# Root product of a graph convolution's second pass moved into an edge stage, normalised rows kept transposed

## The diff under test

The fifth block leaves the projection: `acc` is filled with the bias alone, and the transposed rows are written over `xn` instead of into a ring. The first root product is then done in the second edge stage (`root`): ScalarE copies the tile's columns to `xT`, TensorE multiplies, VectorE adds to `acc`, in the steps 0, 3 and 6 after `root_start`. The second pass's root matrix gets a place of its own (`root2`). In the third stage `keys` reads the columns where they lie, and `outputs` copies them; the transposes, and the copies that led to them or from them, are left out there.

```diff
-        NBLK = (4, 5)
+        NBLK = (4, 4)
+        root2 = moe[:, 2560:3072].rearrange("p (k d) -> p k d", d=D)
+        def columns_of(t):
+            return xn[:, t, :].rearrange("p (k n) -> p k n", n=P)
+        def hx_columns(n, t):
+            return xT[:, t % 3] if n == 0 else columns_of(t)
 ... hx_pe
-                    if j < 4 and g > 0:
+                    if g > 0:
                         pe.wait_ge(s_he[j], g)
-                    elif j == 4: ...
-                        last = nc.tensor.matmul(pb[j][:, 0:width], xT[:, g % 3, k, :], wcat[:, k, 512 * j:512 * j + width],
+                        last = nc.tensor.matmul(pb[j][:, :], hx_columns(n, t)[:, k, :], wcat[:, k, 512 * j:512 * (j + 1)],
 ... hx_act
-                nc.scalar.activation(xT[:, g % 3, :, :], pb[6 + g % 2]...
+                nc.scalar.activation(hx_columns(n, t), pb[6 + g % 2]...
 ... hx_dve
-                        v.tensor_tensor(acc[:, t, :], pb[4][:, 0:D], bc[:, 3, :], ALU.add).then_inc(s_he[4], 1)
+                v.tensor_copy(acc[:, t, :], bc[:, 3, :]).then_inc(s_he[4], 1)
+        def root_start(j):
+            return 3 if j == 0 else DONE_AT[j - 1] + 3
+        def root_steps(c):
+            for j in range(T):
+                if 0 <= c - root_start(j) < 8:
+                    yield j, c - root_start(j)
 ... gather_pe
             def pass2(j, u):
+                    pe.wait_ge(s_rev, 2 * T + min(j + 2, T))
-                        ... wcat[:, k, R * D:]
+                        ... root2[:, k, :]
+            def root(j, u):
+                if u == 3:
+                    if j == 0:
+                        pe.wait_ge(s_wl, 16 * KC)
+                    pe.wait_ge(s_qxT, 2 * T + j + 1)
+                    pe.wait_ge(s_po, max(j - 1, 0))
+                    for k in range(KC):
+                        last = nc.tensor.matmul(pb[4][:, 0:D], xT[:, 3 + j % 2, k, :], wcat[:, k, R * D:],
+                                                start=(k == 0), stop=(k == KC - 1))
+                    last.then_inc(s_rmm, 1)
             def keys(i, u):
-                if i < T and u == 0: ...        # transposes of xn, and on ScalarE the copy to xT
-                        last = nc.tensor.matmul(pb[(3, 6)[i % 2]][:, :], xT[:, i % 3, k, :], wkv[:, k, 0:512],
+                        last = nc.tensor.matmul(pb[(3, 6)[i % 2]][:, :], columns_of(i)[:, k, :], wkv[:, k, 0:512],
             def outputs(i, u):
-                if u == 2: ...                  # transposes of a copy of xn
 ... gather_dve
+            def root(j, u):
+                if u == 6:
+                    dve.wait_ge(s_rmm, T + j + 1)
+                    dve.wait_ge(s_acc, CK + root_start(j) + u + 1)
+                    at = one(acc, ranked(nc.vector, j))
+                    v.tensor_tensor(at, at, pb[4][:, 0:D], ALU.add).then_inc(s_rev, 1)
+                    dve.wait_ge(s_rev, 2 * T + j + 1)
 ... gather_act
+            def root(j, u):
+                if u == 0:
+                    if j >= 2:
+                        act.wait_ge(s_rmm, T + j - 1)
+                    ac.activation(xT[:, 3 + j % 2, :, :], one(xn, ranked(nc.scalar, j))..., ACT.Copy).then_inc(s_qxT, 1)
             def pass2(j, u):
+                    act.wait_ge(s_rev, 2 * T + j + 1)
             def outputs(i, u):
-                if u == 0: ...                  # copy of xn to stage
-                if u == 3: ...                  # copy of the transposed rows from PSUM
+                if u == 1:
+                    ac.activation(xT[:, i % 3, :, :], one(xn, ranked(nc.scalar, i))..., ACT.Copy)
 ... SyncE
-            sp.wait_ge(s_he[4], T)
```

More of the change, by code:

```diff
@@ L276, in gps_block @@
         s_qst = sem("s_qst")
-        s_yst = sem("s_yst")
         s_hst = [sem(f"s_hst{j}") for j in range(2)]
@@ L312, in gps_block @@
         s_po = sem("s_po")
-        s_ytr = sem("s_ytr")
         s_yxT = sem("s_yxT")
@@ L330, in gps_block @@
         s_acc = sem("s_acc")
-        s_ktr = sem("s_ktr")
-        s_kxT = sem("s_kxT")
         s_kmm = sem("s_kmm")
@@ L444, in columns @@
                 act.wait_ge(s_ht, g + 1)
[L445 to L448, removed]
+                if n == 0 and t >= 3:
+                    act.wait_ge(s_hm, hx_blocks(0, t - 3) + NBLK[0])
+                nc.scalar.activation(hx_columns(n, t), pb[6 + g % 2][:, 0:KC * P].rearrange("p (k n) -> p k n", n=P),
                                      ACT.Copy).then_inc(s_hT, 1)
@@ L478, in hx_dve @@
                     dve.wait_ge(s_hm, hx_blocks(n, t) + j + 1)
[L479 to L482, removed]
-                        v.tensor_tensor(acc[:, t, :], pb[4][:, 0:D], bc[:, 3, :], ALU.add).then_inc(s_he[4], 1)
+                    v.tensor_copy(hst[:, (n * T + t) % 2, 2 * j:2 * j + 2, :],
+                                  pb[j][:, :].rearrange("p (a d) -> p a d", d=D)).then_inc(s_he[j], 1)
+                v.tensor_copy(acc[:, t, :], bc[:, 3, :]).then_inc(s_he[4], 1)
         groups = [range(0, 2)] + [range(a, min(a + 3, T)) for a in range(2, T, 3)]
@@ L524, in gnn_root_sp @@
             for k in range(KC):
-                sp.dma_start(wcat[:, k, R * D:], roots[n].rearrange("(k p) n -> k p n", p=128)[k]).then_inc(s_wl, 16)
+                sp.dma_start((wcat[:, k, R * D:], root2[:, k, :])[n], roots[n].rearrange("(k p) n -> k p n", p=128)[k]).then_inc(s_wl, 16)
         def mw1(n, z):
@@ L731, in pass2 @@
                     pe.wait_ge(s_po, j)
+                    pe.wait_ge(s_rev, 2 * T + min(j + 2, T))
                     for k in range(KC):
-                        last = nc.tensor.matmul(pb[4][:, 0:D], xT[:, j % 3, k, :], wcat[:, k, R * D:],
+                        last = nc.tensor.matmul(pb[4][:, 0:D], xT[:, j % 3, k, :], root2[:, k, :],
                                                 start=(k == 0), stop=(k == KC - 1))
                     last.then_inc(s_pm, 1)
-            def keys(i, u):
[L739 to L743, removed]
+            def root(j, u):
[8 more added lines that the diff above has]
+                    last.then_inc(s_rmm, 1)
+            def keys(i, u):
                 if i < T and u == 2:
-                    pe.wait_ge(s_kxT, i + 1)
                     if i == 0:
@@ L756, in keys @@
                     for k in range(KC):
-                        last = nc.tensor.matmul(pb[4][:, :], xT[:, i % 3, k, :], wkv[:, k, 512:1024],
+                        last = nc.tensor.matmul(pb[4][:, :], columns_of(i)[:, k, :], wkv[:, k, 512:1024],
                                                 start=(k == 0), stop=(k == KC - 1))
@@ L793, in outputs @@
             def outputs(i, u):
[L795 to L801, removed]
                 if u == 5:
@@ L916, in gather_pe @@
                 if n == 1:
+                    for j, u in root_steps(c):
+                        root(j, u)
                     for j, u in pass2_steps(c):
@@ L1325, in gather_act @@
             ac = nc.scalar
+            def root(j, u):
+                if u == 0:
+                    if j >= 2:
+                        act.wait_ge(s_rmm, T + j - 1)
+                    ac.activation(xT[:, 3 + j % 2, :, :], one(xn, ranked(nc.scalar, j)).rearrange("p (k n) -> p k n", n=P),
+                                  ACT.Copy).then_inc(s_qxT, 1)
             def pass2(j, u):
@@ L1350, in keys @@
             def keys(i, u):
[L1352 to L1357, removed]
                 if i < T and u == 3:
@@ L1373, in outputs @@
             def outputs(i, u):
[L1375 to L1379, removed]
+                if u == 1:
                     if i >= 3:
                         act.wait_ge(s_ymm, i - 2)
-                    ac.activation(xT[:, i % 3, :, :], pb[2][:, 0:KC * P].rearrange("p (k n) -> p k n", n=P), ACT.Copy)\
+                    ac.activation(xT[:, i % 3, :, :], one(xn, ranked(nc.scalar, i)).rearrange("p (k n) -> p k n", n=P), ACT.Copy)\
                         .then_inc(s_yxT, 1)
@@ L2208, in ahead @@
                     next(weights, None)
-            hx_dve(dve, 1, (1, 3, 4), ahead)
+            hx_dve(dve, 1, (1, 3), ahead)
             for j in (1, 3, 4):
```

## The computation

```python
xn = _layernorm(x)
# graph convolution of layer 2, two passes of:
W = einsum('rb,bio->rio', comp, basis)               # 8 relations
agg = segment_sum(x[src], seg, R * N) * inv_cnt      # mean for each relation and node
out = einsum('rni,rio->no', agg.reshape(R, N, D), W) + x @ root + bias
# pass 0 on xn, pass 1 on relu(of pass 0)
# mixer of layer 2, on the same xn
q, k, v = split(xn @ w_qkv); k, v = inst_norm(k), inst_norm(v)
mix = (q @ (k^T v) / n) @ w_out + b_out
x = x + out + mix
```

## The kernel as it stood

| what | us |
|---|---|
| median of 3 runs | 2917.0 |
| the profiled execution: time, span | 2918.54, 2916.1 |
| TensorE / VectorE / ScalarE / GpSimd busy, whole span | 2467.4 / 1598.1 / 767.2 / 1583.7 |
| projection of layer 2 | 1138 to 1339 |
| second edge stage | 1360 to 1889.7 |
| third edge stage | 1889.7 to 2425 |

### Profiler output for the unedited kernel

How to read it: one execution, slowest core, us unless ns; L and a number is a source line. 1 busy time by engine, 2 the same in 40 slices (tenths; PEclk the granted TensorE clock), 3 DMA queues, 4 the chain that set the end, 5 groups by cost and what they waited for, 6 DMA issues and landing times.

```text
span 2916.1 us, 39808 instructions
## 1 busy us (share of the span) xinstructions
PE 2467.4 (85%) x9684; PEld 1618.8 (56%) x9684; DVE 1598.1 (55%) x4910; ACT 767.2 (26%) x2309; POOL 1583.7 (54%) x1662
## 2 busy tenths in 40 slices
PE   7999688678866998997889888888888884999994
PEld 3344355445535885444555555555555553888883
DVE  7755565767755424634666766567776665111113
ACT  3599322222313222210111111111111112332331
POOL 1377677777753541003777777577777771222220
PEclk9999899887877999998999989899999986999997
DMA  5311233334434776434555555433333443665565
GB/s 197 129 59 68 77 105 105 98 111 119 120 108 155 235 236 198 173 130 170 173 188 172 183 176 188 142 105 106 105 106 115 122 119 106 206 221 203 200 216 181
DMA packets 210658, 432.23 MB, mean 148 GB/s; under 512 B 39760, under 2 KB 129678, under 8 KB 201006
## 3 DMA queue, kind: packets, MB, share of 16 engines
q1 hardware_dynamic: 131528, 234.19, 23.4%
q0 software_dynamic: 75440, 192.81, 21.9%
q10 hardware_dynamic: 3510, 3.20, 0.3%
HBM read 326.29 MB, written 103.77 MB: 147 GB/s over the span
## 4 chain that ended last, share of the span: by engine, by line
PE 41%; DMA 11%; DVE 3%; issue 3%; POOL 2%; DVEq 1%; ACT 0%; SPq 0%; POOLq 0%; ACTq 0%
DMA Gf<-hx_d,gid 9%; PE pb L692 9%; PE pb L982 7%; PE pb L423 7%; PE pb L969 7%; PE pb L725 6%; POOL Gf L626 2%; PE pb L751 1%; PE pb L757 1%; DVE xc L1098 1%; DMA hst<-y_d 1%; PE pb L809 1%; DVE oh L1068 1%; PE pb L764 0%; PE pb L955 0%
## 5 line engine op out<-in xcount | busy, mean ns | idle before, releaser
L626 POOL DMA_INDIRECT Gf<-hx_d,gid x1245 | 1198.3, 962 | 626.4 <-issue 428.8
L692 PE MATMUL pb<-Gf,oh 128*128 128x256 f32 (+1 forms) x2490 | 802.0, 433 | 245.4 <-DMA Gf<-hx_d,gid 177.1
L692 PEld LDWEIGHTS pb<-Gf,oh 128*128 128x128 f32 x2490 | 463.5, 208 | 528.5 <-issue 200.9
L1098 DVE TENSOR_TENSOR xc<-xc,pb 128x264 f32 (+1 forms) x830 | 348.9, 420 | 300.5 <-PE pb L692 273.2
L423 PE MATMUL pb<-wcat,xT 128*128 128x512 f32 x900 | 377.1, 573 | 3.2 <-ACT hst L464 3.1
L1068 DVE TENSOR_SCALAR oh<-iota,dstl,inv 128x128 f32<-128x128 f32 x830 | 297.1, 359 | 0.1
L1016 ACT ACTIVATE moe<-pb,parT 128x256 f32<-128x256 f32 (+1 forms) x384 | 170.3, 448 | 424.2 <-PE pb L969 418.8
L423 PEld LDWEIGHTS pb<-wcat,xT 128*128 128x128 f32 x900 | 168.7, 192 | 187.4 <-issue 185.0
L1098 DVE TENSOR_TENSOR accb<-accb,pb 128x256 f32 x415 | 172.9, 417 | 166.0 <-PE pb L692 155.6
L654 POOL DMA_INDIRECT y_d<-moe,desr x112 | 111.8, 998 | 264.7 <-DVE moe L1618 241.0
L648 POOL DMA_INDIRECT moe<-xn_d,tokr x112 | 110.0, 982 | 248.1 <-PE pb L957 149.4
(11 more groups left out here) (372 smaller groups left out, 3063.7 us busy)
## 6 DMA issues: line engine op xcount, KB each, us to landing
hx_d<-hst SPq DMA_DIRECT2D x74, 1024.0 KB, 4.2
tmpb<-in_L_ffn_W_dram SPq DMA_DIRECT2D x32, 1024.0 KB, 5.7
accb<-in_L_ffn_W_dram SPq DMA_DIRECT2D x32, 1024.0 KB, 5.8
Gf<-hx_d,gid POOLq DMA_INDIRECT x1245
tmpb<-in_L_ffn_W_dram SPq DMA_DIRECT2D x32, 512.0 KB, 4.1
accb<-in_L_ffn_W_dram SPq DMA_DIRECT2D x32, 512.0 KB, 4.5
moe<-dl_d SPq DMA_DIRECT2D x52, 256.0 KB, 3.7
b2c<-in_L_ffn_b_dram SPq DMA_DIRECT2D x64, 128.0 KB, 5.5
```

The source lines that it names most:

```text
L626: nc.gpsimd.indirect_dma_start(G[:, q, 0:D], None, hx2_d if n == 2 else hx_d, bass.IndirectOffsetOnAxis(gid[:, c:c + 1], axis=0)).then_inc ...
L692: nc.tensor.matmul(pb[bank[c % len(bank)]][:, 0:width], oh[:, k % OHN, :], G[:, q, 0:width], start=True, stop=True).then_inc(s_sg, 1)
L1098: v.tensor_tensor(at, at, pb[bank[c % len(bank)]][:, 0:width], ALU.add).then_inc(s_acc, 1)
```

## A guess before measuring

TensorE was taken to bound the projection, GpSimd's gathers the edge stages. From 2917 us, 19 us came off (21.5 less 2.5 for VectorE) and 3 us of gather slips were added: 2901 us, range 2893 to 2912.

## Measured

New time over old: 0.9926, so faster.

| | before | after |
|---|---|---|
| median, us | 2916.89 (2915.76 to 2919.18, 4 runs) | 2894.58 (2890.31 to 2895.99, 4 runs) |
| profiled execution: time, span, us | 2918.54, 2916.1 | 2890.31, 2888.5 |
| granted clock, whole span | 0.921 | 0.930 |

The ratio is 0.9926, with a 95% interval of 0.9914 to 0.9938: 22 us less. The profiled execution of after is the fastest of its four, 4 us under the median, and the one with the highest clock: 0.930 over the span, against 0.919 to 0.922 in the other three. Stages are compared with that in mind. One correction to the description of the kernel: its 25 tiles are of 128 rows, the last of 53, and not of 125 each.

What follows compares the result with a forecast made beforehand.

Steps and rivals of the forecast that it cites:

- two terms that lessen the gain: VectorE holding early projection tiles, 2.5 us back, and gathers slipping in the second edge stage, 3 us.
- TensorE alone bounds the projection, and a root product is worth 0.86 us of a tile: Projection before the second edge stage: TensorE busy 200.73 of 201 us; removing the root product saves 21.5 us over 25 tiles.
- VectorE holds the first eight tiles near 7.4 us and gives 2.5 us back: Projection, first eight or so tiles: VectorE's waits and bias copy keep tiles near 7.4 instead of 7.09 us, 2.5 us lost.
- The moved products make gathers slip by 3 us in the second edge stage: Second edge stage: 25 root products, 26.0 us of TensorE, make some gathers slip, about 0.1 us a tile, 3 us.
- The third edge stage loses work but no time: Third edge stage: transposes and copies go, but gathers keep their cadence of 1.26 us, so nothing is gained.
- The way to the other side: Second edge stage: products (26 us) and VectorE's waits (12.5 us) add 38.5 us, giving 2936 us; slower had chance 0.04.
- the ring of gathers: Second edge stage: GpSimd's successive gathers, taken to set its pace at 1.27 us each.

## Afterwards

### Why the prediction held, and where its terms were off

The kernel got 22.3 us faster (2916.9 to 2894.6), and the main cause is the root product's TensorE time in the projection of layer 2: that stage fell from 200.3 to 179.3 us, 21.0 of the 22.3. With the product put back there, and the rows still kept transposed, the kernel took 2918.2 us and the stage 200.9. With the move alone, the third edge stage's old transposes and copies put back, it took 2893.3 us.

The forecast was 2901 us, in a range of 2893 to 2912. The time lies inside, but 6 us below the likeliest case and less than 2 us from the end of the range: of its two terms that lessen the gain, one was too large and the other was not seen. Step by step:

- *TensorE alone bounds the projection, and a root product is worth 0.86 us of a tile.* Right: a steady tile went from 7.95 to 7.09 us, 0.86 less.
- *VectorE holds the first eight tiles near 7.4 us and gives 2.5 us back.* This did not happen. VectorE's turn took 7.24 us there, with one halt of 0.27 us for ScalarE's square root in it, but TensorE started the third to the eighth tile every 7.09 us all the same. That VectorE fell 0.15 us a tile behind cost TensorE nothing in those tiles. What was lost came at the ninth: VectorE waited 1.91 us for the load of the last tile's rows, and TensorE stood still for 0.58 us behind it. The first nine tiles, with the slow start of the first (8.56 instead of 6.87 us of matmuls), took 1201.7 - 1135.4 = 66.3 us, where nine at 7.09 plus that start make 65.5: 0.8 us. No run tells the load's share in that from VectorE's lag. So the stage gave 21.0 us and not 19.
- *The moved products make gathers slip by 3 us in the second edge stage.* No such loss was seen, and one of 3 us is not excluded. With the product's copy, matmuls and add left out altogether the kernel took 2895.9 us (ratio to before 0.9921 to 0.9954), as long as with them (0.9914 to 0.9938); an interval is 7 to 10 us wide. The traces with the moved product show that stage at 530.0 and 533.4 us, those without it at 532.9, 532.0 and 536.0. A gather went from 1.276 to 1.271 us.
- *The third edge stage loses work but no time.* Right: 550.3 us before, 549.5 after, and 548.9 with the old work put back.
- *The way to the other side: the products and VectorE's waits stand in the ring of gathers in full, for 2936 us.* It did not come about. Even with each product done twice the kernel took 2899.2 us (2893.3 to 2904.6).

Two things explain how the second edge stage took the work with no loss that can be seen. First, it goes by GpSimd's gathers. With half of the second pass's projection left out there TensorE was busy for 47.6 us less, and a gather still took 1.266 us; the stage lost 5.8 us of 530, of which 3.3 are its end, where no gather is left.

Second, 26 us of new products raised TensorE's busy time by only 7.7 us (464.7 to 472.4), since other matmuls ran shorter: the second pass's projection took 197.5 us instead of 213.2. The stage's mean granted clock was 0.96 in the trace of the changed kernel, 0.95 with the third stage's old work put back and 0.97 with the product twice. It was 0.91 before the change, 0.91 with the product left out, 0.91 with it back in the projection, and 0.91 where the product stays but half of the second pass's projection is left out. The clock has two levels, 1.2 and 2.4 GHz, so a higher mean is more of the time at the upper one, and TensorE waited less for gathered rows there (32.4 us instead of 49.7).

The third edge stage shows the same in reverse. The transposes that it lost were about 20 us of TensorE in the trace of before (busy us, mean ns):

```profile
L742 PE MATMUL pb<-ident,xn 128*128 128x128 f32 x50 | 10.0, 284 | 0.0
L799 PE MATMUL pb<-ident,stage 128*128 128x128 f32 x50 | 9.9, 280 | 0.0
```

Yet its busy time fell only from 437.2 to 434.8 us, and with them put back it was 430.8. Its clock was 0.93 and 0.95 in the two traces with the transposes, and 0.89 to 0.91 in the five without.

That the denser work is what kept the clock up is a reading of these traces and not shown by itself, as no run set the clock. Nor is the size of it sure for every execution: over the whole span the changed kernel's clock was 0.930 in the profiled one and 0.919 to 0.922 in the other three, and the kernel before had 0.915 to 0.930 in 13. The Trainium skill, "TensorE: Matmul & The Clock Gate", Part 1, says that the gate's level follows how busy the array has recently been; by that rule, the traces agree, at 0.91 against 0.95 to 0.97.

The forecast let the new work cost 3 us by slips and counted TensorE's load as the old busy time plus 26 us; that other matmuls would run shorter beside it was not in it. On the cost of one gather: the Trainium skill, "DMA: Bandwidth & Descriptors", Latency and other measured facts, puts about 1 us of GpSimd's own emission before the first byte of a DMA that it issues. The trace's 0.95 us of busy GpSimd for each gather is in line with that, though it does not show when the first byte left, and there are 0.32 us between one and the next on top.

### What to carry to other kernels

Work that belongs to a tile is cheapest in the stage that another engine bounds. Here, moving it out of a stage where TensorE is busy all the time gave nearly its full duration back (0.86 us a tile, 21.0 us of 21.5), and removing work from a stage that goes by its gathers gave nothing that can be told from noise (100 transpose instructions, under 1 us). Before a stage gets shorter, look at the engine that is second, and then at what it really holds up. VectorE had 7.1 of 8 us in the early tiles, and its turn of 7.24 us was longer than TensorE's new 7.09; still the whole of those tiles lost only 0.8 us, around one late load.

### What the runs showed of the hardware

- More work on TensorE can go with shorter matmuls of its other work. In the second edge stage 100 instructions more brought the mean of the 512-column matmul from 662 to 619 ns (664 without them again), with the stage's granted clock at 0.96 instead of 0.91. In two further traces with the added work it was 636 and 627 ns, at 0.95 and 0.97.
- GpSimd's indirect gathers (128 rows, 1 KB each) keep a cadence of 1.27 to 1.28 us in a stage where TensorE is busy 424.8 to 490.0 us. Where the rows of the changed kernel say that TensorE was last to release a gather, the idle time before it is 0.35 us in the mean (115 gathers, the longest 2.4 us), against 0.31 us where nothing was waited for (292). So most of the idle time put down to TensorE is not TensorE's: 0.04 us for each of 115 make about 4 us in the stage.
